# Graph attention and expert layer: x normalised before the index work, splits spread over steps, results added to the output

## The diff under test

x is loaded first, by SP, and the edges by the ScalarE queue. The statistics of the first ten windows are taken, those windows start, and the other windows' statistics and the index work stand between the normalisations. The node table is stored in six parts of falling size instead of five equal ones. The comparison of neighbouring keys is made in the layout of the edges (112 blocks of steps by 256) rather than after transposing them. ScalarE makes the first and second part of a feature split, VectorE the two subtractions, and the operations of one window are spread over five steps. The table with x plus bias in memory is gone: x is loaded again after the loop and GpSimd's queue adds the bias to it. The rows of x plus the sum go straight to the output, the tiles' results are added there, with a bounds check that drops the padding rows, and the final copy is gone.

```diff
+STORES = ((0, 5), (5, 5), (10, 5), (15, 5), (20, 3), (23, 2))
+FIRST = 10
+XPARTS = ((0, 8), (8, 8), (16, 9))
+SEL_AT = 15
...
         def _(sp):
-            sp.wait_ge(s_pad, 5)
...
             for g in range(XG):
...
...
-            sp.dma_start(x_bias[:, :], gnn_bias.partition_broadcast(NODES)).then_inc(s_bias, 16)
+            sp.dma_start(bias_b[:, :], gnn_bias.partition_broadcast(P)).then_inc(s_bias, 16)
...
+            for w0, n in STORES:
+                sp.wait_ge(s_hf, w0 + n)
+                sp.dma_start(node_tab[w0 * P:(w0 + n) * P, :].rearrange("(w p) c -> p w c", p=P),
+                             hf_all[:, w0:w0 + n, :]).then_inc(s_tab, 16)
...
+            sp.wait_ge(s_src, 2)
             for kb in range(2):
+                sp.dma_start(drel_log[kb * KC:(kb + 1) * KC, :], drel_bf[:, kb, :]).then_inc(s_logs[0], 16)
+            store_attributes(0)
+            sp.wait_ge(s_logs[0], 16 * (2 + NPROD))
             for q in range(NQ):
+                if q == 2:
+                    store_attributes(1)
+                if q == KC // 4:
+                    sp.wait_ge(s_logs[1], 16 * NPROD)
...
             sp.wait_ge(s_hd, NK)
-            sp.wait_ge(s_biased, 16)
-            sp.dma_start(xs[:, 0:NW - 1, :], x_bias[...]).then_inc(s_xb, 16)
+            for i, (w0, n) in enumerate(XPARTS):
+                whole_n = min(w0 + n, NW - 1) - w0
+                sp.dma_start(xs[:, w0:w0 + whole_n, :], x[...]).then_inc(s_x[i], 16)
...
-            sp.dma_start(result[0:(NW - 1) * P, :]..., xs[:, 0:NW - 1, :]).then_inc(s_pads, 16)
+            sp.dma_start(out[0:(NW - 1) * P, :]..., xs[:, 0:NW - 1, :]).then_inc(s_pads, 16)
...
-            sp.dma_start(out, result[0:NODES, :]).then_inc(s_out, 16)
-            sp.wait_ge(s_out, 16)
         def _(pool):
-            pool.wait_ge(s_bias, 16)
-            pool.dma_start(x_bias[:, :], x[:, :], accum_op=ALU.add, max_dma_last_dim=8192).then_inc(s_biased, 16)
-            pool.wait_ge(s_tab, 16 * (NW // XG))
+            pool.wait_ge(s_tab, 16 * len(STORES))
             pool.wait_ge(s_src, 1)
             for k in range(NK):
                 if HF_AT <= k < RING:
-                    pool.wait_ge(s_split, 4 * min(2 * (k - HF_AT) + 2, NW))
+                    pool.wait_ge(s_rest, min(2 * (k - HF_AT) + 2, NW))
...
+            for i, (w0, n) in enumerate(XPARTS):
+                pool.wait_ge(s_x[i], 48 if i == len(XPARTS) - 1 else 32)
+                pool.dma_start(xs[:, w0:w0 + n, :], bias_b[:, :].unsqueeze(1).broadcast_to([P, n, C]), accum_op=ALU.add).then_inc(s_xb[i], 16)
...
-                        out=result[:, :], out_offset=...
-                        in_=y_out[:, v * TB + j, :], in_offset=None, compute_op=ALU.add).then_inc(s_add[v], 16)
+                        out=out[:, :], out_offset=...
+                        in_=y_out[:, v * TB + j, :], in_offset=None, compute_op=ALU.add,
+                        bounds_check=NODES - 1, oob_is_err=False).then_inc(s_add[v], 16)
         def _(act):
+            def split_hi(w):
+                hi = h_parts[:, w, 0, :].rearrange("p (h d) -> p h d", h=H)
+                act.activation(hi, hf_all[:, w, H:HALL].rearrange("p (h d) -> p h d", h=H)[:, :, 0:D], ACT.Copy).then_inc(s_hi, 1)
+            def split_mid(w):
+                act.wait_ge(s_rest, w + 1)
+                act.activation(h_parts[:, w, 1, :], hr[:, w % 2, :], ACT.Copy).then_inc(s_mid, 1)
...
+                if T + 5 < NW:
+                    split_hi(T + 5)
+                if T + 3 < NW:
+                    split_mid(T + 3)
         def _(pe):
             turn_window(0)
             for w in range(NW):
...
+                if w == SEL_AT:
+                    place_blocks()
+            place_attributes(0)
+            place_dst()
...
+            place_attributes(1)
...
+            for n in range(NCH // 2):
+                for c in (2 * n, 2 * n + 1):
+                    t = mm(bank[5 + n % 2][:, c % 2 * EB:(c % 2 + 1) * EB], head_copies[:, c % (NCH // 2), :], turns[:, c // (NCH // 2), :], start=True, stop=True)
         def _(dve):
+            for w in range(FIRST):
+                window_stats(w)
+            spread_of_x(0, FIRST)
...
+            scale_of_x(0, FIRST, 1)
             for w in range(NW):
                 normalise(w)
+                if FIRST + 2 * w < NW:
+                    window_stats(FIRST + 2 * w)
...
+                if w == 10:
+                    block_ends()
...
+            step_offsets()
+            split_attributes(0)
+            step_targets()
+            keys()
+            split_attributes(1)
...
+            def split_rest(w):
+                dve.wait_ge(s_hi, w + 1)
+                if w >= 2:
+                    dve.wait_ge(s_lo, w - 1)
+                dve.tensor_tensor(hr[:, w % 2, :]..., rows, hi, ALU.subtract).then_inc(s_rest, 1)
+            def split_lo(w):
+                dve.wait_ge(s_mid, w + 1)
+                dve.tensor_tensor(h_parts[:, w, 2, :], hr[:, w % 2, :], h_parts[:, w, 1, :], ALU.subtract).then_inc(s_lo, 1)
...
+                if T + 4 < NW:
+                    split_rest(T + 4)
+                if T + 3 < NW:
+                    split_lo(T + 3)
                 if T < NK:
                     products(T)
-                if T + 2 < NW:
-                    split(T + 2)
```

More of the change, by code:

```diff
@@ L153, in bass_gnn_moe @@
         ea_f, at = part_of(big, at, [BC, 2, EB * EF])
+        key, _ = part_of(big, 0, [KC, 2, EB])
+        in_step, _ = part_of(big, 2 * EB, [KC, 2, EB], BF16)
+        turns, _ = part_of(big, 3 * EB, [KC, 2, EB], BF16)
         dst_f, at = part_of(big, at, [BC, 2, EB])
@@ L264, in bass_gnn_moe @@
         tile_cmp = after_pass([1, 2, NTP * NE])
-        tile_q, _ = part_of(key, 0, [1, 4, NTP])
+        tile_q = after_pass([1, 4, NTP])
         tile_expert = sb("tile_expert", [1, NTP], I32)
@@ L295, in bass_gnn_moe @@
         s_hf = sem("s_hf")
-        s_split = sem("s_split")
+        s_hi = sem("s_hi")
+        s_rest = sem("s_rest")
+        s_mid = sem("s_mid")
+        s_lo = sem("s_lo")
         s_tab = sem("s_tab")
@@ L694, in keep_ex @@
                 act.activation(ex[:, c % 2, :, :].rearrange("p j e -> p (j e)"), bank[7][:, 0:2 * P], ACT.Copy).then_inc(s_exe, 1)
-            act.wait_ge(s_resets, 1)
+            act.wait_ge(s_logs[0], 16 * (2 + NPROD))
+            for w in range(5):
+                split_hi(w)
+            for w in range(3):
+                split_mid(w)
             for T in range(NK + BACK + 2):
@@ L891, in project, with place_blocks, place_dst, place_attributes @@
                 t.then_inc(s_hps, 1)
-            pe.wait_ge(s_src, 2)
+            def place_blocks():
+                pe.wait_ge(s_sel, 1)
+                for a in range(2):
+                    t = mm(bank[4][:, 0:NKP], block_no[:, a:a + 1].broadcast_to([BC, P]), sel[:, a, :], start=a == 0, stop=a == 1)
+                for kb in range(2):
+                    for a in range(2):
+                        t = mm(bank[4][0:KC, 2 * P + kb:2 * P + kb + 1], sel[:, a, kb * KC:(kb + 1) * KC], block_no[:, a:a + 1], start=a == 0, stop=a == 1)
+                t.then_inc(s_selps, 1)
+                for j in range(2):
+                    for a in range(2):
+                        t = mm(bank[5][:, j * NKP:(j + 1) * NKP], src_f[:, a, j * P:(j + 1) * P], sel[:, a, :], start=a == 0, stop=a == 1)
+                t.then_inc(s_selps, 1)
+            def place_dst():
+                for kb in range(2):
+                    for a in range(2):
+                        t = mm(bank[7][0:KC, kb * EB:(kb + 1) * EB], sel[:, a, kb * KC:(kb + 1) * KC], dst_f[:, a, :], start=a == 0, stop=a == 1)
+                t.then_inc(s_selps, 1)
+                for j in range(2):
+                    for a in range(2):
+                        t = mm(bank[6][:, j * NKP:(j + 1) * NKP], dst_f[:, a, j * P:(j + 1) * P], sel[:, a, :], start=a == 0, stop=a == 1)
+                t.then_inc(s_selps, 1)
+            def place_attributes(kb):
+                for c in range(EF):
+                    for a in range(2):
+                        t = mm(bank[ATTR_BANKS[kb][c]][0:KC, 0:EB], sel[:, a, kb * KC:(kb + 1) * KC],
+                               ea_f[:, a, :].rearrange("p (e c) -> p c e", c=EF)[:, c, :], start=a == 0, stop=a == 1)
+                t.then_inc(s_selps, 1)
             turn_window(0)
@@ L897, in _ @@
                     turn_window(w + 1)
+                if w == 0:
+                    pe.wait_ge(s_wsb, 2)
                 project(w)
-            def turn_keys(n):
-                if n >= 2:
-                    pe.wait_ge(s_keyc, n - 1)
-                for q in range(4):
-                    c, j = (4 * n + q) // 2, (4 * n + q) % 2
-                    t = pe.transpose(bank[n % 2][0:CH, q * P:(q + 1) * P], key[:, 2 * CH * c + j:2 * CH * (c + 1):2], ident[:, :])
-                t.then_inc(s_keyps, 1)
@@ L907, in _ @@
-            pe.wait_ge(s_key, 1)
-            pe.wait_ge(s_xT, NW)
```

(159 more changed lines are left out.)

331 lines of the change are left out of this document (118 added, 213 removed).

## The computation

```python
def _L0_gnn_ref(x, W, a_src, a_dst, edge_W, edge_b, bias, edge_attr, edge_index):
    h = (x @ W.T).reshape(n, H, D)                      # 3125 nodes, 8 heads of 32
    h_src, h_dst = h[src], h[dst]                       # 50000 edges, sorted by dst
    alpha = jnp.einsum('ehd,hd->eh', h_src, a_src) + jnp.einsum('ehd,hd->eh', h_dst, a_dst)
    enc = jax.nn.relu(edge_attr @ edge_W.T + edge_b).reshape(-1, H, D)
    alpha = alpha + jnp.sum(enc * h_dst, axis=-1)
    alpha = jnp.where(alpha >= 0, alpha, 0.2 * alpha)
    amax = jax.ops.segment_max(alpha, dst, num_segments=n)
    ex = jnp.exp(alpha - amax[dst])
    denom = jax.ops.segment_sum(ex, dst, num_segments=n)
    attn = ex / jnp.maximum(denom[dst], 1e-10)
    return jax.ops.segment_sum(h_src * attn[..., None], dst, num_segments=n).reshape(n, H * D) + bias

x = x + _L0_gnn_ref(_layernorm(x), ...)
x = x + _L0_ffn_ref(_layernorm(x), ...)   # router, top 2 of 6 experts, three layers each
```

## Where the time went without the edit

| what | before |
|---|---|
| time, median of 3 | 1062.55 us (1061.64 to 1062.62) |
| the profiled execution: time, span | 1066.61 us, 1064.8 us |
| busy: PE, VectorE, ScalarE, GpSimd | 844.5, 737.8, 524.4, 610.3 us |
| first gather of the edge loop | 102.62 us |
| last gather of the edge loop | 700.61 us |
| first scatter-add of the tiles | 881.74 us |
| last scatter-add of the tiles | 1048.62 us |

### One profiled run, no edit

How to read it: one execution, slowest core, us unless ns; L and a number is a source line. 1 busy time by engine, 2 the same in 40 slices (tenths; PEclk the granted TensorE clock), 3 DMA queues, 4 the chain that set the end, 5 groups by cost and what they waited for, 6 DMA issues and landing times.

```text
span 1064.8 us, 21176 instructions
## 1 busy us (share of the span) xinstructions
PE 844.5 (79%) x4998; PEld 599.8 (56%) x4999; DVE 737.8 (69%) x2065; ACT 524.4 (49%) x1543; POOL 610.3 (57%) x573
## 2 busy tenths in 40 slices
PE   1788466999999999999999989887455039999991
PEld 0563233666766766666667657554233038888881
DVE  3662898888989989988889888777885404333330
ACT  1054122766766867757667657556343013343330
POOL 2001875777777777777777777720025724555552
PEclk9997677999999999999999999989766569999996
DMA  6349543444545445445445444450606424555555
GB/s 169 68 133 238 152 127 96 135 134 138 142 129 141 134 135 142 131 139 136 134 128 140 127 137 129 126 167 1 207 21 222 168 87 81 96 96 95 94 96 144
DMA packets 84698, 136.12 MB, mean 128 GB/s; under 512 B 16719, under 2 KB 60106, under 8 KB 84539
## 3 DMA queue, kind: packets, MB, share of 16 engines
q0 software_dynamic: 32576, 79.13, 31.5%
q1 hardware_dynamic: 50667, 55.58, 17.4%
q10 hardware_dynamic: 1360, 0.27, 0.1%
HBM read 109.30 MB, written 35.24 MB: 136 GB/s over the span
## 4 chain that ended last, share of the span: by engine, by line
PE 28%; POOL 16%; DMA 12%; issue 11%; DVE 11%; ACT 2%; DVEq 1%; POOLq 0%; SPq 0%; ACTq 0%
POOL ring L533 12%; PE banks L994 11%; DMA result<-msg,work 10%; PE banks L941 7%; PE banks L952 3%; POOL expert_rows L543 3%; PE banks L929 3%; DVE msg L1339 2%; DVE work L1329 2%; DMA ring<-node_tab,src_col 1%; POOL result L559 1%; DVE fwd L1356 1%; ACT work L636 1%; PE banks L1040 1%; PE banks L959 1%
## 5 line engine op out<-in xcount | busy, mean ns | idle before, releaser
L533 POOL DMA_INDIRECT ring<-node_tab,src_col x440 | 457.1, 1039 | 166.8 <-issue 126.5
L994 PE MATMUL banks<-msg,hot 128*128 128x264 f32 x880 | 256.3, 417 | 12.3 <-DVE msg L1339 11.1
L1329 DVE SCALAR_TENSOR_TENSOR work<-work,a_col,banks 128x256 f32<-128x256 f32 x440 | 190.9, 475 | 54.5 <-ACT work L636 35.8
L941 PE MATMUL banks<-hotT,big 128*128 128x256 bf16 x1320 | 196.4, 285 | 18.6 <-DVE big L1309 17.1
L994 PEld LDWEIGHTS banks<-msg,hot 128*128 128x128 f32 x880 | 155.5, 197 | 56.2 <-DVE msg L1339 35.4
L941 PEld LDWEIGHTS banks<-hotT,big 128*128 x1320 | 132.6, 100 | 56.1 <-issue 31.0
L636 ACT ACTIVATE work<-banks 128x512 f32<-128x512 f32 x220 | 128.6, 585 | 57.4 <-DVE work L1329 31.5
L1339 DVE TENSOR_TENSOR msg<-ring,ex 128x528 f32<-128x528 f32 x220 | 153.6, 698 | 0.0
L649 ACT ACTIVATE xn<-iota_free,drel_col 128x128 f32<-128x128 f32 x440 | 150.0, 390 | 0.0
L559 POOL DMA_INDIRECT result<-msg,work x60 | 94.1, 1568 | 94.1 <-DMA result<-msg,work 63.8
L1102 PE MATMUL banks<-big,ring 128*128 128x256 f32 x488 | 116.2, 381 | 1.3 <-ACT big L804 1.3
(11 more groups left out here) (283 smaller groups left out, 939.4 us busy)
## 6 DMA issues: line engine op xcount, KB each, us to landing
drel_b<-drel_log SPq DMA_DIRECT2D x55, 256.0 KB
ring<-expert_rows SPq DMA_DIRECT2D x32, 264.0 KB, 2.7
ring<-node_tab,src_col POOLq DMA_INDIRECT x440, 2.9
ring<-in_L_ffn_expert_w_dram SPq DMA_DIRECT2D x18, 256.0 KB, 5.8
node_tab<-ring SPq DMA_DIRECT2D x5, 680.0 KB, 15.6
x_bias<-in_L_gnn_bias_dram SPq DMA_DIRECT2D x1, 3125.0 KB
x_bias<-in_x_dram POOLq DMA_DIRECT2D x1, 3125.0 KB, 21.8
out_dram<-result SPq DMA_DIRECT2D x1, 3125.0 KB, 12.0
```

The costliest lines, as they stand in the source:

```text
L533: pool.indirect_dma_start(out=gath[:, k % RING, j, :], out_offset=None, in_=node_tab[:, :], in_offset=bass.IndirectOffsetOnAxis(ap=src_col ...
L941: t = mm(bank[2 + k % 2][:, half * EB:(half + 1) * EB], flat(h_parts[:, ds(w, 1), s, half * P:(half + 1) * P]), hotT[:, k % 4, :], start=s ...
L994: t = mm(bank[4 + m % 2][:, 0:CA], hot[:, m % 3, j, :], msg[:, m % 3, j, :], start=j == 0, stop=j == 1)
L1329: t = dve.scalar_tensor_tensor(prod[:, k % NPR, half, :], renc[:, k % 2, half, :], a_col[:, half, 1:2], bank[2 + k % 2][:, half * EB:(half ...
```

## On the chip

Run time went down by 5.6%.

The changed kernel takes 1003.4 us (median of 4 runs, 999.32 to 1012.06) against 1062.59 us for the kernel before: a ratio of 0.944, with a 95% interval from 0.9366 to 0.9515. The profiled execution has a span of 997.4 us, 67.4 us less than before. The medians are only 59.2 us apart: the profiled execution of the changed kernel, 999.32 us, is the fastest of its four, and that of the kernel before took 1066.61 us.

What follows compares the result with a forecast made beforehand. GpSimd's unbroken gathers were taken to bound the edge loop, its end following the first gather. 1062.5 us less 49 for the loop and 12.5 for the end gave 1001 us, range 985 to 1020.

Steps and rivals of the forecast that it cites:

- 49 us were put on the loop: Edge loop: an earlier first gather, an earlier first step and shorter first steps were together to save about 49 us.
- The loop's end follows the first gather: Edge loop: GpSimd never rests through its 440 gathers of 1039 ns, so the loop's end moves with the first gather.
- A gain of about 45 us: Start of the gathers: earlier windows and a small last store bring the first gather from 102.62 to near 57 us.
- The first step at 75 to 80 us: Start of the loop's steps: attribute and key work done at 75 to 80 us, against a first step near 114 before.
- The splits: First 25 loop steps: two of four split operations on ScalarE make each step some 0.6 us shorter.
- part of the 11.1 us: Edge loop: steps catch up with the gathers, so part of GpSimd's 11.1 us of waits on feature splits goes.
- About 12.5 us: Kernel end: the result's copy to the output, 12.0 us to landing, disappears, saving about 12.5 us with its issue.
- The bias added after the loop: After the last look-up: some 45 us should hide the bias addition; in the slower case it delays the second normalisation 15 us.
- the feared doubling: Serial chain of tiles: bounds check doubles each scatter-add's cost; with the bias delay, near 1075 us; slower given 0.04.

## Afterwards

### Why the prediction came out right, and which of its steps were wrong

The main cause: two things in the kernel before each kept the edge loop from starting early, and the change removes both. One was the order of the early work. With the index work ahead of the windows, the last part of the node table, which the gathers wait for, was issued for storing only at 87 us, and the first step began at 113.9 us (how much of that the index work, the key comparison and the late windows each took was not separated). The other was making a table of x plus bias in memory. Removing only one brings little:

- The kernel before without that table made its first gather 11.6 us earlier, at 91.0 us, but its first step still began at 113.8 us; the ratio is 1.0 (0.9973 to 1.0026).
- The changed kernel with that table's traffic put back had its windows as early as without it, but made its first gather at 103.6 us and its first one-hot matrix at 110.7 us; the ratio is 0.9857, and that includes what the moved splits and the missing copy are worth.

With both gone the gathers start at 55.3 and the steps at 74.5 us, the loop is over 62.2 us earlier (751.4 to 689.3 us), and the ratio is 0.944. Of the 62.2 us, 47.3 are the earlier first gather. The other 14.9 were won on the way, and the feature splits, of which half moved from VectorE to ScalarE, are enough to account for them: with the splits back on VectorE the gathers took 603.8 us from the first to the last instead of 583.3.

- **The total.** Forecast were 1001 us in a range of 985 to 1020; measured were 1003.4. That the sum came so close is in part luck. In the two traces its terms were off in opposite directions: 49 us were put on the loop, which gave 62.2, and 12.5 on the end, which gave 6.1. The traces are also 67.4 us apart where the medians are 59.2, so each term is known to some us only.
- **"The loop's end follows the first gather."** Half right. With the gathers held back until 75.6 us, 20.3 us later, the loop ended 22.5 us later. But the reason given, that GpSimd never rests, made it the only limit. With half of the gathers left out GpSimd waited 307.5 us for places in the ring, and a step still took 2.59 us instead of 2.65. The steps on the other engines are nearly as long as two gathers. An engine without waits was read as the limit; the second limit, within 3% of it, doesn't show in its waits.
- **"A gain of about 45 us" for the first gather.** The size was right (47.3), and its parts came near: the first window normalised at 16.05 us (14 forecast), the last 31.4 us later (38), the first gather 7.8 us after that (5). What was missing is a condition. The prediction mentioned the table of x plus bias only as something the store ran against, and counted the early windows as enough. They are not: with windows just as early (last rows copied at 51.8 us) and that table's traffic put back, the first gather came at 103.6 us, as before the change. There SP took 43.7 us to issue a small DMA behind the 3125-fold broadcast, and the node table's stores, behind it in the same queue, went out from 70.5 us on. A row of the kernel before (41.5 us for the same place in the queue) gave a hint of it; there the last window was so late that the last store was issued right behind it.
- **"The first step at 75 to 80 us."** Right: 74.5 for the first one-hot matrix. That this had to move as well is borne out by the kernel before without the table, where the gathers started 11.6 us earlier, the first one-hot stayed at 113.8 us, and the waits for splits grew from 11.1 to 20.9 us. This, too, needed the table gone: with its traffic back the first one-hot came at 110.7 us, because the data it is made from are stored on SP behind the node table (at 94.9 us instead of 58.3).
- **The splits.** The prediction gave them some 0.6 us a step and "part of the 11.1 us", 4 us of its 49. That term was too small. With all four operations back on VectorE the changed kernel took 1024.5 us, 21 us more (16 by the ratios); GpSimd's waits for splits grew from 0.9 to 17.9 us. The gathers now start 19 us ahead of the steps (11 before); that slow first steps therefore cost more than they did is likely, but was not tried by itself.
- **"About 12.5 us" for the copy.** Wrong by half. GpSimd drains for 7.0 us after its last scatter-add. The copy of 12.0 us had hidden it. With the copy put back the end of the span followed the start of the last scatter-add by 15.4 us instead of 10.0.
- **The bias added after the loop, and the bounds check.** Both cost nothing that the traces show, as forecast: from the loop's end to the last scatter-add the shift stays at 61 to 62 us. The 60 scatter-adds take 1.55 us each (median) with the bounds check as without it, so the feared doubling did not come.

### What to carry to other kernels

List everything that holds back the start of a loop, and expect little from removing one such thing alone; here taking the table away was worth nothing, the rest of the change without that 1.4%, the two together 5.6%. Look at the time that the issue of a small DMA takes on its queue: where it was long here, at 41.5 and 43.7 us, it stood behind a long DMA and went back to 0.5 us when that was gone. Whether such a delay costs anything is told by what stands behind it: with late windows the last store was not held up by it, with early ones all stores were. Before counting the removal of a last transfer in full, look for what else ends in its shadow.

### What the runs showed of the hardware that was not expected

While a DMA wrote one row of 1 KB 3125 times, the DMA engines moved 65 to 72 GB/s in 0.31 to 0.33 of their time, and the next DMA of its queue took 41.5 us to issue (43.7 in the run with the table put back); the same small kind of DMA took 0.43 to 0.47 us to issue in the changed kernel. GpSimd's drain at the end of the program took 7.0 to 7.1 us in all eight traces; what sets its length was not tried. And a loop in which GpSimd issues gathers without a gap ran only 2.7% more steps in the same 300 us (116 instead of 113) when half of them were left out.
